# Norm, transposes and projections ordered half by half ahead of both attention layers

## The diff under test

VectorE's `ln` now does moments and normalising of half 0, then the moments of half 1, the low parts of half 0, and then normalises half 1. The high and low parts of half 1 are made between the second and the third projection block, and TensorE transposes half 1 there. On GpSimd the fills of `VAP` and `HOT` wait until both halves are normalised; `HOT` gets a place of its own that survives, and is built only in layer 0. The low part of the weights comes between the halves in layer 0 and ahead of the norm in layer 1. The first weight load goes out after two of the four loads of `x`. TensorE runs 16 (layer 0) or 40 (layer 1) matmuls of the identity into an unused bank ahead of the first transposes.

```diff
-        HOT = at(68, "HOT", [128, PAIRS, 128], F32R)
+        HOT = at(28, "HOT", [128, PAIRS, 128], F32R)
...
-        counts = at(28, "counts", [128, 2, K0 * NT, E])
+        counts = at(24, "counts", [128, 2, K0 * NT, E])
...
                 sp.dma_start(X[:, 2 * n:2 * n + 2, :], x[:, 2 * n:2 * n + 2, :]).then_inc(sem(f"x_in{n}"), 16)
-            sp.dma_start(wqr[:], wqkv0).then_inc(sem("wq_in0"), 16)
+                if n == 1:
+                    sp.dma_start(wqr[:], wqkv0).then_inc(sem("wq_in0"), 16)
...
-            ln(0)
+            ln(0, (0,))
+
+            pool.wait_ge(sem("xn"), 4)
             pool.wait_ge(sem("wq_hi0"), 1)
             low(wql[:], wqr[:], wqh[:], "wq_lo0")
+            ln(0, (1,))
+            pool.wait_ge(sem("xn"), NT)
             g.memset(VAP[:], 1.0).then_inc(sem("va_ones"), 1)
-            head_rows(0)
+            head_rows()
...
-                if i == NTILE - 1:
-
-                    pool.wait_ge(sem("rd_mm"), NTILE)
-                    g.memset(VAP[:], 1.0).then_inc(sem("va_ones"), 1)
-                    head_rows(1)
-            ln(2)
             pool.wait_ge(sem("wq_hi1"), 1)
             low(wql[:], wqr[:], wqh[:], "wq_lo1")
+            ln(2)
+
+            pool.wait_ge(sem("xn"), 8 * 2 + NT)
+            g.memset(VAP[:], 1.0).then_inc(sem("va_ones"), 1)
...
                 for i in range(3):
+                    if i == 2:
+                        xt_high(2 * l, (1,))
                     qkv_high(l, 0, i)
...
             def ln(n, ready_tile):
-                for h in range(NC):
-                    ln_moments(h, ready_tile)
-                for h in range(NC):
-                    ln_norm(n, h)
+                ln_moments(0, ready_tile)
+                ln_norm(n, 0)
+                ln_moments(1, ready_tile)
+                xt_low(n, (0,))
+                ln_norm(n, 1)
...
                 for i in range(3):
+                    if i == 2:
+                        xt_low(2 * l, (1,))
                     qkv_low(l, 0, i)
...
-            def features(l):
-                for h in range(NC):
-                    to_features(2 * l, h)
+            def keep_warm(n, bank):
+
+                for i in range(n):
+                    mm(bank[:, 0:128], ident[:], ident[:], start=True, stop=True)
...
-                features(l)
-                for i in range(3):
-                    qkv(l, 0, i)
+                keep_warm(40 if l else 16, PB[5])
+                to_features(2 * l, 0)
+                qkv(l, 0, 0)
+                qkv(l, 0, 1)
+                to_features(2 * l, 1)
+                qkv(l, 0, 2)
```

More of the change, by code:

```diff
@@ L177, in two_layers @@
         DT = at(16, "DT", [128, KT, T])
-        counts = at(28, "counts", [128, 2, K0 * NT, E])
-        scan = [at(29 + i / 2, f"scan{i}", [128, K0 * NT, E]) for i in range(2)]
-        fits = at(30, "fits", [128, NTILE, E])
+        counts = at(24, "counts", [128, 2, K0 * NT, E])
+        scan = [at(25 + i / 2, f"scan{i}", [128, K0 * NT, E]) for i in range(2)]
+        fits = at(26, "fits", [128, NTILE, E])
         WR = at(154.25, "WR", [128, 2, 768])
@@ L384, in low, with head_rows @@
                 g.tensor_tensor(dst, src, f32(hi), ALU.subtract).then_inc(sem(then), 1)
-            def head_rows(l):
+            def head_rows():
                 g.memset(f32(HOT[:]), 0.0).then_inc(sem("hot"), 1)
                 for i, first in enumerate((0, 32, 72, 104)):
-                    pool.wait_ge(sem("hot"), 5 * l + i + 1)
+                    pool.wait_ge(sem("hot"), i + 1)
                     g.affine_select(out=HOT[:], in_=f32(HOT[:]), compare_op=ALU.not_equal, fill=1.0, base=-first,
                                     pattern=[[-1, PAIRS], [0, 128]], channel_multiplier=1).then_inc(sem("hot"), 1)
-            ln(0)
+            ln(0, (0,))
+            pool.wait_ge(sem("xn"), 4)
             pool.wait_ge(sem("wq_hi0"), 1)
             low(wql[:], wqr[:], wqh[:], "wq_lo0")
+            ln(0, (1,))
+            pool.wait_ge(sem("xn"), NT)
             g.memset(VAP[:], 1.0).then_inc(sem("va_ones"), 1)
-            head_rows(0)
+            head_rows()
             pool.wait_ge(sem("const"), 6)
@@ L657, in _ @@
             act.wait_ge(sem("bq_in"), 32)
-            xt_high(0)
+            xt_high(0, (0,))
             stacked(0)
@@ L727, in _ @@
             high(woh[:], wor[:], "wo_hi")
-            xt_high(2)
+            xt_high(2, (0,))
             stacked(1)
@@ L999, in _ @@
             ln(0, lambda t: dve.wait_ge(sem(f"x_in{t // 2}"), 16))
-            xt_low(0)
             dve.wait_ge(sem("bq_in"), 32)
@@ L1172, in _ @@
             ln(2, lambda t: dve.wait_ge(sem(f"x_in{t // 2}"), 32))
-            xt_low(2)
             dve.wait_ge(sem("wo_in"), 32)
@@ L1561, in attention @@
                 qkv(l, 1, 2)
-                pe.wait_ge(sem("hot"), 5 * (l + 1))
+                pe.wait_ge(sem("hot"), 5)
                 for n in range(B * G // 2):
```

## The computation

```python
x = x + _L0_attn_ref(_layernorm(x), Wq, bq, Wk, bk, Wv, bv)
x = x + _L0_ffn_ref(_layernorm(x), w_router, wg, wu, wd, sg, su, sd)
x = x + _L1_attn_ref(_layernorm(x), Wq, bq, Wk, bk, Wv, bv, Wo, bo)
x = x + _L1_ffn_ref(_layernorm(x), Wg, W1, W2, W3, A1, B1, A2, B2, A3, B3)
...
def _layernorm(x, axis=-1, eps=1e-05):
    m = jnp.mean(x, axis=axis, keepdims=True)
    v = jnp.var(x, axis=axis, keepdims=True)
    return (x - m) / jnp.sqrt(v + eps)
```

## The kernel as it stood

| | us |
|---|---|
| median of 3 runs | 730.73 |
| time of the profiled execution | 731.6 |
| its span in the profile | 729.4 |
| TensorE busy in the span | 653.3 (90%) |
| layer 0: first transposes of half 0 begin | 10.16 |
| layer 0: first projection matmul / first replicating matmul (after three blocks) | 18.97 / 24.77 |
| layer 1: last matmul of the routed experts begins its pair at | 381.72 |
| layer 1: first transposes of half 0 begin | 395.18 |
| layer 1: first projection matmul / first replicating matmul | 400.91 / 406.90 |
| 8 transposes of one half, in both places | 1.94 and 1.97 |

### Its profile

One profiled execution on the slowest core, in us unless ns is written; L12 is line 12 of the kernel. 1 busy time (PEld: TensorE's weight loads), 2 busy tenths in 40 slices (PEclk: granted clock), 3 DMA queues, 4 the chain that ended last, 5 costly groups with the idle time before them and its releaser, 6 DMA issues. The chain is left out here.

```text
span 729.4 us, 10749 instructions
## 1 busy us (share of the span) xinstructions
PE 653.3 (90%) x3873; PEld 474.2 (65%) x3873; DVE 380.9 (52%) x860; ACT 276.3 (38%) x489; POOL 205.5 (28%) x241
## 2 busy tenths in 40 slices
PE   1999977999989999999982999989899999799994
PEld 1756645778856666666651756667578887588873
DVE  8556753753343333333326555857944446944444
ACT  3556555334312121212113566654653333233331
POOL 7013450257201212121227023560212322123220
PEclk9999999999999999999996999999899999999998
DMA  2600019473321121212116000010102121021200
GB/s 80 220 1 2 2 61 415 170 285 113 129 80 30 37 38 30 45 30 44 22 23 216 1 1 3 23 45 0 44 1 88 43 84 48 0 87 43 73 0 30
DMA packets 20594, 48.94 MB, mean 67 GB/s; under 512 B 2368, under 2 KB 13504, under 8 KB 20544
## 3 DMA queue, kind: packets, MB, share of 16 engines
q1 hardware_dynamic: 16464, 43.11, 17.1%
q0 software_dynamic: 4080, 5.15, 4.1%
HBM read 37.82 MB, written 10.43 MB: 66 GB/s over the span
## 5 line engine op out<-in xcount | busy, mean ns | idle before, releaser
L384 POOL TENSOR_TENSOR W1L<-W1R,W1H 128x1024 fp32r<-128x1024 f32 (+1 forms) x28 | 52.2, 1867 | 145.3 <-ACT W1H L520 145.3
L1710 PE MATMUL PB<-WE,XGT 128*128 x184 | 84.5, 603 | 0.4 <-issue 0.4
L493 POOL DMA_INDIRECT total<-RY,out_row x23 | 36.0, 1565 | 155.8 <-DVE RY L1169 155.8
L886 DVE TENSOR_REDUCE MX<-PB 128x2 f32<-128x512 f32 (+1 forms) x96 | 60.6, 683 | 35.8 <-PE PB L1411 35.6
L718 ACT ACTIVATE RHT<-PB 128x512 f32<-128x512 f32 x23 | 13.7, 597 | 141.9 <-PE PB L1753 141.9
L615 ACT ACTIVATE P<-PB 128x512 f32<-128x512 f32 x96 | 52.1, 595 | 23.7 <-PE PB L1488 19.7
L520 ACT ACTIVATE XKh<-XK 128x512 fp32r<-128x512 f32 x42 | 26.6, 633 | 82.7 <-DVE XK L1262 81.4
L1254 DVE TENSOR_TENSOR XM<-SK,PB 128x512 f32<-128x512 f32 x28 | 19.2, 686 | 72.1 <-PE PB L1318 38.3
L1710 PEld LDWEIGHTS PB<-WE,XGT 128*128 128x128 f32 x184 | 34.0, 194 | 34.8 <-issue 34.7
L1760 PE MATMUL PB<-WE,RHT 128*128 x230 | 55.7, 389 | 0.8 <-ACT RHT L718 0.8
L1760 PEld LDWEIGHTS PB<-WE,RHT 128*128 128x128 f32 x230 | 41.8, 190 | 12.5 <-issue 7.7
(11 more groups left out here) (269 smaller groups left out, 1585.2 us busy)
## 6 DMA issues: line engine op xcount, KB each, us to landing
WE<-in_we SPq DMA_DIRECT2D x16, 960.0 KB, 7.7
W1R<-in_w SPq DMA_DIRECT2D x14, 768.0 KB, 4.4
WR<-in_w SPq DMA_DIRECT2D x10, 384.0 KB, 3.5
slots<-empty SPq DMA_DIRECT2D x1, 2990.0 KB, 11.8
XG<-slots SPq DMA_DIRECT2D x23, 130.0 KB, 2.1
X<-in_x SPq DMA_DIRECT2D x4, 256.0 KB, 4.5
total<-X SPq DMA_DIRECT2D x1, 1024.0 KB, 4.7
X<-total SPq DMA_DIRECT2D x4, 256.0 KB, 3.6
```

The lines of the kernel that those rows point to most:

```text
L384: g.tensor_tensor(dst, src, f32(hi), ALU.subtract).then_inc(sem(then), 1)
L493: g.indirect_dma_start(out=total0, out_offset=bass.IndirectOffsetOnAxis(ap=out_row[:, i % 4:i % 4 + 1], axis=0), in_=RY[:, i % 2, :], in_o ...
L886: v.tensor_reduce(out_(slot), bank_view(PB[A_BANKS[(2 * unit + slot) % 4]][:]), axis=AX.X, op=ALU.max)\
L1710: last = mm(PB[3 * (j % 2) + n][:], XGT[:, j % 2, kt, :], cols_of(ev, kt * WGU + n * 512, 512), start=kt == 0, stop=kt == KT - 1)
```

## Measured

Faster: a run takes 0.75% less time than it did.

| | median us | runs | ratio to before, 95% interval |
|---|---|---|---|
| before (same chip) | 730.73 | 7 | |
| the change | 725.66 (723.57 to 727.42) | 7 | 0.9925 (0.9899 to 0.9952) |
| the change, timed again later | 726.24 (723.15 to 730.8) | 12 | 0.9951 (0.9929 to 0.9973) |

The change gains about 5 us, and 4.2 us in the second timing (before was 730.46 there; by the ratio it is 3.6). Its first profiled run was the fastest of its seven: 723.57 us with a span of 720.2, against 729.4 in the profile before. That pair of profiles differs by 9.2 us, more than the medians do; how the rest goes is part of the explanation.

The account below looks back on a forecast made before the run. TensorE, busy 90% of the span, waits for the norm (VectorE, GpSimd beside it) ahead of each attention. Gains 5.6 + 2.4 + 0.6 = 8.6 take 730.7 to 722.1 us; predicted 722.0, 717.5 to 726.0 in 8 of 10 cases.

Parts of the forecast that it names:

- three terms: Gains forecast for the whole kernel: 5.6 us in layer 0, 2.4 in layer 1, 0.6 for the identity matmuls.
- The norm held by GpSimd in layer 0: Layer 0, half 1: normalising falls from 7.00 to 1.35 us; first projection starts near 12.4 instead of 18.97.
- The fear that the fills would slow the small steps of the projections instead: Moved fills slow VectorE's low parts and copies, third block waits in both layers: about 733 us; slower had chance 0.02.
- The net gain of layer 0: Layer 0: earlier first projection, less 0.5 to 1.2 us for half 1's work between the blocks, leaves 5.6 us.
- The gain of layer 1: Layer 1: first projection near 397.8 instead of 400.91; 2.4 us stay, up to 1.5 more with a better clock.
- The identity matmuls: Ahead of the transposes in both layers: they end several us too early, so only 0.6 us counted in all.
- The sum: Whole kernel: 5.6 + 2.4 + 0.6 = 8.6 us gained, from 730.7 to 722.1 us.

## Review

### Why the prediction was right in its range and too high in its gain

The main cause of the measured gain is that GpSimd's fills no longer stand beside the norm of layer 0. In the kernel before, VectorE's four normalising instructions of half 1 took 7.00 us beside a weight split, two memsets and four selects on GpSimd; after the change they take 1.39. With one added wait that puts the fills behind the norm, and nothing else of the change, the norm took 2.88 us and the kernel 724.23 and, timed again, 726.15 us, against 730.92 and 730.46 before; the whole change took 725.66 and 726.24. The half order, the single build of the head selector, the earlier weight load and the identity matmuls together thus add nothing to that one wait that these runs can show. They are not without effect one by one: without the identity matmuls the rest took 727.63 us, 3.4 us more than the one wait in the same series (10 and 4 runs).

The forecast was 722.0 us, in a range of 717.5 to 726.0, a gain of 8.6 made of three terms. The first timing, 725.66, lies in the range, and the gain was 5.1; the second, 726.24, lies just above it, with a gain of 4.2.

- **The norm held by GpSimd in layer 0: right.** It was forecast to go from 7.00 to 1.35 us with the first projection near 12.4; it went to 1.39, and projections started at 12.13 and 12.45. Two sizes inside that sum were off and cancelled: the transposes took 1.09 us instead of 1.94, and the wait for the high and low parts behind them 1.85 instead of 1.4. The fear that the fills would slow the small steps of the projections instead was unfounded: the low parts (1.29 us for two), which read PSUM, were not held by the selects. The Trainium skill, "SBUF — State Buffer", section "SBUF: two separate sides", says that VectorE and GpSimd share one pair of ports as an exclusive lock, held for a whole instruction, which concerns VectorE instructions in a two-port mode and, against a GpSimd instruction that reads SBUF, those with two SBUF inputs. The trace agrees in which instructions were held: the normalising ones, from SBUF to SBUF, were, and those that read PSUM were not. Three of the four took 1.31 or 1.32 us, about one select of 1.09 us each; the first took 3.28 us, beside three GpSimd instructions in a row.
- **The net gain of layer 0: 5.6 forecast, 6.8 and 5.0 measured** at the first replicating matmul in two profiles of the same kernel. The difference between the two is a stretch at half clock on the projection blocks. The forecast had charged 0.5 to 1.2 us for the transposes of half 1 and the parts made between the blocks; against the 5.80 us that the three blocks took before, they took 5.82 in the first profile and 7.35 in the second. The first was luck of the clock: before, in every other kernel of this case, and in the change's own second profile, four to seven of the projection matmuls of layer 0 lasted 0.63 us, and in that one profile none did.
- **The gain of layer 1: 2.4 forecast, 1.5 and 1.0 measured.** The start of the projections moved as forecast (3.5 us earlier, forecast 3.1), but from there to the first replicating matmul took 7.9 us instead of 6.0. Transposes of half 1 now stand in between (0.8 us), the low part of half 1 is waited for (0.5 us), and nine of the eighteen matmuls took 0.63 us, against seven before. The forecast had charged 0.7 for all that. Even the 1.5 and 1.0 are measured against a single profile of before: the kernel with the one wait runs the same instructions in layer 1 as the kernel before, and its stretch took 23.57 and 23.43 us instead of 24.55, since its clock came up earlier in the projection blocks (one and three matmuls of 0.63 us instead of seven). Beside that, the change's 23.01 and 23.55 are a gain of 0.5 us or none.
- **The identity matmuls: 0.6 forecast, 2.0 to 2.9 by the medians, and not where they were put.** Without them the kernel took 727.63 us, against 725.66 with them and 724.72 with 54 in place of 40 in layer 1. But in layer 0 two of three profiles with them had the clock at half in the projections all the same. In layer 1 taking them away changed the stretch from 23.01 to 23.03 us, and 54 in place of 40 changed it to 23.08. TensorE stood idle for another 1.84 to 2.51 us between the transposes and the projections, where no identity matmul was put. In the one profile without them 2.8 us were lost elsewhere, between the first replicating matmul of layer 0 and the end of the last expert, where the clock was at half in two places and the change has full clock. Why, these runs do not show.
- **The sum.** It took every microsecond won at the start as kept, with a clock as in the one trace before. The step that missed is the size of the term for layer 1: 2.4 forecast, 1.5 measured at best and 1.0 in the second profile, of which 1.0 to 1.1 also appear in the kernel with the one wait, whose layer 1 is as before. The clock, forecast to give 0.6 on top, cost about 1.5 us on layer 0's blocks in the second profile against the first. A span of 723.5 us in the second profile is 5.9 below the 729.4 of before, and the two changed stretches make up 5.97 of it (4.97 and 1.00); the two others differ by 1.6 us less and 1.7 more, and cancel. The time outside the span, 0.3 to 0.7 us longer by the medians, takes some of the rest. The 9.2 us of the first pair of profiles came from a fortunate run after and, before, 1.67 us of half clock at the experts' start.

What the rest of the change brings beyond the one wait is lost in the intervals, which reach 1.6 us to either side in the side by side timing; that it is nothing is not shown. The single build of the head selector, the earlier weight load and the place of the weights' low part were never tried alone. Which part of the longer time outside the span belongs to which edit was not tried.

The Trainium skill, "TensorE: Matmul & The Clock Gate", section "What's actually happening", says that the same kernel shows a different number of slow matmuls from run to run. The traces agree: in one profile of the change no projection matmul of layer 0 lasted 0.63 us, in the other seven did.

### What to carry to other kernels

When a VectorE instruction from SBUF to SBUF lasts several times what its twin lasts, look at GpSimd's list beside it before reordering anything else; moving constants and fills behind the critical step was one line here and worth as much as the whole change. A start that moves ahead by 3 us is worth that only if the blocks behind it do not lengthen, so measure at the first place where both kernels do the same work again. Where runs of one kernel differ by 4 us, a single pair of profiles (9.2 us here) is no measure of a gain of 5.

### What the runs showed of the hardware that was not expected

- In the kernel before, one normalising instruction, which takes 0.40 us alone, was held by several GpSimd instructions in a row: 3.28 us over a split and two memsets that follow each other closely, then 1.31 us for each of the next three beside selects of 1.09 us. VectorE's moments (1.40 us for four) were not held beside the 1.82 us split in the kernel after, though they read SBUF too.
- With the same instructions and the same 1.85 us of idle TensorE in front, the projections of layer 0 ran at full clock in one execution (0.39 us for a matmul) and largely at half in another (0.63 us). The idle time in front alone did not decide it.
- The places of half clock move from profile to profile over the whole span, also where TensorE's work is the same: at the first expert tile (eight matmuls in 5.36 and 5.39 us in two profiles, 3.69 in others) and at 480 to 485 us (granted clock 0.66 in one profile, 1.00 in another). One such place cost 0.9 to 1.7 us.
